# Soft mixture in groups of four tiles, two combine logits ahead of the dispatch logits, and the Gelu table loaded early

## The chip, the cores and the metric

The kernel runs on one core of a Trainium2 chip. The metric is the device time of one execution in microseconds (us), median of several runs. Four engines compute: TensorE (PE, with the loading of its weights as PEld), VectorE (DVE), ScalarE (ACT) and GpSimd (POOL). SyncE (SP) issues the DMAs. Engines wait for each other through semaphores only, and each works through its own instructions in the order in which they are written.

## The reference, cut to what matters

The model is a stack of two gated blocks on x, 8 sequences of 56 tokens with 128 features. The change touches the second of four steps, a soft mixture of experts with 512 slots:

```python
def _L0_ffn_ref(x, gamma_x, gamma_slot, slot_embeds, w1, w2):
    xn = rms_norm(x, gamma_x)
    se = rms_norm(slot_embeds, gamma_slot)
    logits = jnp.einsum('bsd,etd->bset', xn, se)
    dispatch = jax.nn.softmax(logits, axis=1)
    slots = jnp.einsum('bsd,bset->betd', xn, dispatch)
    h = jax.nn.gelu(slots @ w1, approximate=False)
    processed = h @ w2
    combine = jax.nn.softmax(logits.reshape(b, s, e * t), axis=-1)
    out = jnp.einsum('bnd,bsn->bsd', processed.reshape(b, e * t, d), combine)
    return out
...
x = x + jnp.tanh(g_xattn[0]) * _L0_xattn_ref(ctx_1024, _layernorm(x, axis=-1))
x = x + jnp.tanh(g_ffn[0]) * _L0_ffn_ref(_layernorm(x, axis=-1), ...)
x = x + jnp.tanh(g_xattn[1]) * _L1_xattn_ref(_layernorm(x, axis=-1), ctx_1024, ...)
x = x + jnp.tanh(g_ffn[1]) * _L1_ffn_ref(_layernorm(x, axis=-1), ...)
```

The first step aligns each sequence to 1500 context rows by dynamic time warping; it takes the first 170 us or so and the change leaves it as it is. The third adds two projections, the fourth is a mixture of eight experts.

## The kernel before, in words

There is no scheduler: the order on each engine is the order of the code in that engine's block. Semaphores are counted, and the eight PSUM banks and three large regions of SBUF are used again from stage to stage.

Tokens lie two sequences to a tile of 128 columns: 56 tokens of one at 0 to 55, 56 of the other at 64 to 119, TT = 4 tiles in all. The 512 slots are KS = 4 blocks of 128. The mixture goes through these stages; the lines are those of the kernel before.

- **Normalised tokens.** `transpose_tokens(2, t)` (L665) turns each tile, ACT copies it out (`tokens_out`, L492).
- **x by w1.** `xw_product(t)` (L814) multiplies the tokens by w1 into bank 1 + t, ACT copies it out (`xw_out`, L606). Since dispatch, w1 and Gelu come in that order, (dispatch x tokens) w1 is worked out as dispatch x (tokens w1).
- **Dispatch logits** (L826), slots down and tokens across: four products, one for each block of slots. DVE takes the maximum (L1213) and subtracts it (L1214), ACT takes the exponential (L614), DVE the sum (L1222) and its inverse `d_inv` (L1224).
- **Combine logits** (L832), tokens down and slots across: four products, one for each tile, into bank 1 + t where `xw_product(t)` was. DVE takes the maximum (L1219), ACT the exponential (L619).
- **Turns.** The dispatch weights are turned 16 times (L838) and copied out by ACT (L623); the combine weights are turned 16 times (L845) and copied out by DVE (L1227).
- **The tile loop**, 32 tiles, in pairs. `slot_tile(n)` gives tile n its pair of sequences t = n // 8, its sequence h = n % 2 and its block k. `hidden(n)` (L856) is the first-layer product: 56 rows of weights from the lower or the upper half of the array's rows, by h, into one of four banks. ACT applies Gelu with the scale `d_inv` (L630) into `h_s`, a ring of NHR = 4. `combined(n)` (L867) is the combination: 64 columns of weights in the left or right half of the array, by h, which adds four blocks k up in bank 0 or 1. The two tiles of a pair have different h, so they lie in different halves. All operands are fp32, and each such product shows as two matmul records.
- **After eight tiles**, so for each t: DVE copies the bank out (`z_s`, L1241), PE turns it (`by_hidden`, L879), DVE copies that (L1245), PE multiplies by w2 (`second_layer`, L888), and DVE adds the result to x (`add_soft`, L1235). For t = 0 to 2 the two PE parts are set between pairs of the loop, for t = 3 they come behind it, between the two parts of `mean_and_bias` (L908, L910) of the third step.

In the loop as written, two first-layer products are followed by the two combinations of the pair before them:

## Time and profile before

| what | value |
| --- | --- |
| median of 3 runs | 295.24 us (294.68 to 295.56) |
| the profiled execution, its own time | 295.14 us |
| its span, first to last instruction | 293.1 us |
| PE busy | 228.2 us, 78% of the span |
| DVE busy | 191.9 us, 65% |
| ACT busy | 144.3 us, 49% |
| mean granted clock of TensorE | 0.918 of full speed |
| 32 first-layer products (L856), 64 records | 18.9 us busy |
| 32 combinations (L867), 64 records | 18.2 us busy |
| 32 Gelus (L630) | 20.1 us busy, 684 ns each |

The profiled execution lies 2.0 us above its span, for what is before the first and after the last instruction, and 0.1 us under the median. Busy times of two engines overlap, so what they add up to says nothing. The records of PE overlap too: the ends of matmuls are modelled, and their starts are what to measure by.

### The profile page before, as it was taken

Reading aid. Unit: us, or ns where it says so; the run is one execution under the profiler, and the core shown is the slowest. Engines: PE = TensorE matmul, PEld = TensorE weight load, DVE = VectorE, ACT = ScalarE, POOL = GpSimd, SP = SyncE. Lnnn points to the kernel's source line nnn. Section 1 sums busy time; section 2 is a strip of 40 time slices with the busy share of each in tenths; the row PEclk is TensorE's granted clock in tenths of the full one; section 3 lists DMA queues with packets and bytes.
Section 4 is the critical chain, followed back from the end, with each engine's and each line's share of the span. In section 5 each row is a group of like instructions: output and inputs, shape, how many; then the busy total and the mean of one; then the engine's idle time right before and its main releaser. Section 6 shows DMA issues by size and latency. Waiting matters only on the chain.

```text
span 293.1 us, 4064 instructions
## 1 busy us (share of the span) xinstructions
PE 228.2 (78%) x1230; PEld 135.4 (46%) x1230; DVE 191.9 (65%) x926; ACT 144.3 (49%) x298; POOL 34.6 (12%) x35
## 2 busy tenths in 40 slices
PE   7799979878777560000079999999999999999995
PEld 7565638444442230000059964623333695545454
DVE  7588988999999968888887976901122555231125
ACT  5676959567556450000044836775544455344330
POOL 7699930000010000000000000000000000000000
PEclk9999995999999996555559999999999999999999
DMA  5999708000000016000000000000000000340001
GB/s 147 234 218 224 182 7 279 1 3 0 0 1 1 0 52 238 1 0 0 1 0 1 2 2 0 0 2 0 0 0 2 1 2 1 121 132 0 0 0 34
DMA packets 19204, 13.86 MB, mean 47 GB/s; under 512 B 1893, under 2 KB 17006, under 8 KB 19182
## 3 DMA queue, kind: packets, MB, share of 16 engines
q1 hardware_dynamic: 19182, 13.60, 17.6%
q8 instruction: 10, 0.16, 0.2%
q14 instruction: 12, 0.10, 0.1%
HBM read 13.35 MB, written 0.24 MB: 46 GB/s over the span
## 4 chain that ended last, share of the span: by engine, by line
PE 52%; DVE 33%; SPq 5%; issue 3%; ACT 2%; DMA 2%; DVEq 0%
DVE region_w L1157 9%; PE ps L959 7%; PE ps L969 7%; PE ps L867 6%; PE ps L856 5%; DVE xsq_s L1178 5%; SPq L380 5%; PE ps L792 4%; DVE xsq_s L1172 4%; PE ps L659 3%; DVE region_w L1149 3%; DVE xsq_s L1171 3%; DVE region_x L1152 3%; DVE region_x L1141 2%; DMA ctx_n<-in_ctx_dram 2%
## 5 line engine op out<-in xcount | busy, mean ns | idle before, releaser
L781 PE MATMUL ps<-keys_x,ones 128*100 128x344 f32 x4 | 2.6, 799 | 41.3 <-ACT keys_x L584 41.3
L647 ACT ACTIVATE region_x<-ps,b_t 128x448 f32<-128x448 f32 x32 | 19.8, 633 | 21.5 <-PE ps L959 19.2
L463 POOL TENSOR_TENSOR region_x<-ctx_n 100x1280 f32<-100x1280 f32 x12 | 27.8, 2320 | 5.2 <-DVE bb_n L1085 3.7
L630 ACT ACTIVATE region_d<-ps,d_inv 128x512 f32<-128x512 f32 x32 | 20.1, 684 | 16.5 <-PE ps L856 16.5
L1157 DVE TENSOR_TENSOR_SCAN region_w<-region_x,region_w 128x100 f32<-128x100 f32 x50 | 21.3, 427 | 3.5 <-ACT region_w L554 1.2
L1295 DVE SCALAR_TENSOR_TENSOR region_d<-ps,b_t,region_d 128x448 f32<-128x448 f32 x7 | 4.8, 684 | 28.0 <-PE ps L969 28.0
L1178 DVE CUSTOM_DVE_ANT_0 xsq_s<-xsq_s,region_x 128x101 f32<-128x101 f32 x70 | 18.6, 265 | 5.9 <-ACT region_x L571 2.0
L959 PE MATMUL ps<-xt_s,region_x 128*128 128x448 f32 x56 | 22.3, 541 | 0.0
L969 PE MATMUL ps<-region_x,region_w 128*128 128x448 f32 x56 | 22.2, 539 | 0.0
L560 ACT ACTIVATE region_x<-region_x,tiny 128x500 bf16<-128x500 bf16 (+2 forms) x15 | 10.3, 683 | 22.3 <-DVE region_x L1141 22.3
L584 ACT ACTIVATE keys_x<-keys,lane_sel 128x43 f32<-128x43 f32 x8 | 1.9, 317 | 38.9 <-DVE keys L1178 38.9
L1094 DVE TENSOR_REDUCE aa_n<-region_x 100x10 f32<-100x1280 f32 x12 | 17.8, 1481 | 4.3 <-POOL region_x L463 4.3
L781 PEld LDWEIGHTS ps<-keys_x,ones 128*100 128x100 f32 x4 | 1.0, 277 | 42.0 <-issue 42.0
L856 PE MATMUL ps<-region_x,region_d 56*128 56x512 f32 x64 | 18.9, 639 | 0.1
L1172 DVE TENSOR_SCALAR xsq_s<-key,keys 128x100 f32<-128x100 f32 x70 | 18.4, 263 | 0.0
L659 PE MATMUL ps<-ident,ones 128*128 128x128 f32 x108 | 17.0, 319 | 1.7 <-POOL ident L432 1.7
L867 PE MATMUL ps<-region_d 128*64 128x512 f32 x64 | 18.2, 617 | 0.1
L740 PE MATMUL ps<-region_x,neg_i 128*128 128x500 f32 (+2 forms) x22 | 11.8, 619 | 8.2 <-DVE region_w L1157 8.2
L659 PEld LDWEIGHTS ps<-ident,ones 128*128 128x128 f32 x108 | 16.3, 234 | 2.5 <-POOL ident L432 1.7
L1141 DVE TENSOR_TENSOR region_x<-region_w 128x100 bf16<-128x100 f32 x70 | 16.6, 238 | 0.0
L510 ACT ACTIVATE region_x<-ps 128x500 f32<-128x500 f32 x24 | 13.8, 583 | 5.6 <-PE ps L676 5.6
L969 PEld LDWEIGHTS ps<-region_x,region_w 128*128 128x128 f32 x56 | 10.6, 190 | 10.4 <-issue 10.4
(193 smaller groups left out, 476.8 us busy)
## 6 DMA issues: line engine op xcount, KB each, us to landing
ctx_n<-in_ctx_dram SPq DMA_DIRECT2D x24, 240.0 KB
region_x<-in_L_ffn_W_dram SPq DMA_DIRECT2D x1, 2048.0 KB, 9.3
region_d<-wt_rows SPq DMA_DIRECT2D x8, 224.0 KB, 4.5
w_s<-in_L_ffn_w_dram SPq DMA_DIRECT2D x2, 256.0 KB, 4.5
ctx_n<-in_ctx_dram SPq DMA_DIRECT2D x24, 10.0 KB
se_n<-n_L_ffn_slot_embeds_dram SPq DMA_DIRECT2D x1, 256.0 KB, 6.4
x_s<-in_x_dram SPq DMA_DIRECT2D x2, 112.0 KB
out_dram<-x_s SPq DMA_DIRECT2D x4, 56.0 KB
```

Source lines behind the costliest of these rows:

```text
L463: g.tensor_tensor(squares[0:N, u % 2, :, :, :], rows, rows, ALU.mult).then_inc(sq_up, 1)
L630: a.activation(h_s[:, n % NHR, :], bank(H_BANKS[n % 4]), ACT.Gelu, scale=d_inv[:, k, 2 * t + h:2 * t + h + 1]).then_inc(h_up, 1)
L647: a.activation(tokens(ht_s[:, e % 2, q, :]), bank(hidden_bank(n))[:, 0:B * S].rearrange("p (b s) -> p b s", b=B), ACT.Gelu, bias=b1_t[:, n ...
L659: T.matmul(bank(free_bank)[:, 0:P], ones[:, :], ident[:, :], start=True, stop=True)
L856: T.matmul(bank(H_BANKS[n % 4]), disp_t[SP * h:SP * h + S, t, k * P:(k + 1) * P], xw_s[SP * h:SP * h + S, t, :], start=True, stop=True).th ...
L867: last = T.matmul(ps[SP * h:SP * h + SP, t % 2, :], comb_t[:, k, at:at + SP], h_s[:, n % NHR, :], start=(k == 0), stop=(k == KS - 1))
L959: T.matmul(bank(hidden_bank(n))[:, 0:B * S], ew1_s[:, e, q * P:(q + 1) * P], tokens(xt_s[:, :]), start=True, stop=True).then_inc(eh_ps, 1)
L969: last = T.matmul(bank(4 + e % 2)[:, 0:B * S], ew2_s[:, e, q, :], tokens(ht_s[:, e % 2, q, :]), start=(q == 0), stop=(q == Q - 1))
L1141: v.tensor_tensor(side_r[:, ring(s), :], cost[:, s, 1:R], cost[:, s, 0:N], ALU.subtract).then_inc(gap_up, 1)
L1157: v.tensor_tensor_scan(cost[:, s + 1, 1:R], least(s, s + 1)[:, 0, :], cost[:, s + 1, 1:R], cost[:, s + 1, 0:1], ALU.min, ALU.add).then_inc ...
L1172: v.tensor_scalar(below[:, i % 2, 1:R], key4[:, :], keys[:, s + 1:s + 2], float(PATH), ALU.is_lt, ALU.mult).then_inc(below_up, 1)
L1178: v.tensor_tensor_reduce(hit[:, i % 2, :], below[:, i % 2, :], move_w[:, s, :], 1.0, 0.0, ALU.add, ALU.max, keys[:, s:s + 1]).then_inc(key ...
```

## The change

It has four parts.

1. `combine_logits(0)` and `(1)` go ahead of the dispatch logits on PE, with their maxima on DVE and their exponentials on ACT; `(2)` and `(3)` stay behind `xw_product(3)`.
2. ACT evaluates Gelu on one column (`tab_s`) directly behind the four copies of the dispatch weights, so that the load of Gelu's table stands there.
3. The first four first-layer products go between the turns of the combine weights (`combine_turned(k)`). Each waits for its own copy of dispatch weights, by `disp_up`, where the first waited for all four.
4. The loop runs in groups of HG = 4 tiles: four first-layer products, then four combinations that lag two tiles behind. The ring `h_s` has eight places and lies in `region_x`, where `disp_e` and `comb_e` were; the fourth of `H_BANKS` is bank 0 in place of 4, and the combinations add up in banks 1 and 4 in place of 0 and 1. `by_hidden` and `second_layer` for t = 0 to 2 stand behind whole groups. Since bank 4 is now the last to be copied, `mean_and_bias(1)` comes ahead of `mean_and_bias(0)`.

```diff
--- before.py
+++ after.py
@@ -77,7 +77,9 @@
...
     XT_BANKS = {2: (5, 6, 7, 0), 3: (0, 1, 2, 3), 4: (4, 5, 6, 7)}
-    H_BANKS = (5, 6, 7, 4)
+    H_BANKS = (5, 6, 7, 0)
+    SUM_BANKS = (1, 4)
+    HG = 4
     LAST_BANKS = (6, 7, 0, 1)
...
@@ -117,8 +119,8 @@
...
         comb_t = region_d[:, 2048:2048 + KS * B * SP].rearrange("p (k n) -> p k n", k=KS)
-        NHR = 4
-        h_s = region_d[:, 4096:4096 + NHR * HID].rearrange("p (r f) -> p r f", r=NHR)
+        NHR = 2 * HG
+        h_s = region_x[:, 0:NHR * HID].rearrange("p (r f) -> p r f", r=NHR)
         y_t = region_d[:, 6144:6144 + Q * B * SP].rearrange("p (q n) -> p q n", q=Q)
...
@@ -609,18 +612,24 @@
...
             tokens_out(2, 3, gam_x[:, 0:1])
+            def combine_exp(t):
+                act.wait_ge(lc_max, t + 1)
+                a.activation(comb_e[:, t, :], bank(1 + t), ACT.Exp, bias=c_nmax[:, t:t + 1],
+                             accum_out=c_sum[:, t:t + 1]).then_inc(lc_exp, 1)
+
+            combine_exp(0)
+            combine_exp(1)
             for k in range(KS):
...
                     xw_out(2 + k)
-            for t in range(TT):
-                act.wait_ge(lc_max, t + 1)
-                a.activation(comb_e[:, t, :], bank(1 + t), ACT.Exp, bias=c_nmax[:, t:t + 1],
-                             accum_out=c_sum[:, t:t + 1]).then_inc(lc_exp, 1)
+            combine_exp(2)
+            combine_exp(3)
             for t in range(TT):
...
                 a.activation(disp_t[:, t, :], bank(XT_BANKS[2][t]), ACT.Copy).then_inc(disp_up, 1)
+            a.activation(tab_s[:, :], eps[:, :], ACT.Gelu)
             act.wait_ge(d_inv_up, 1)
...
@@ -820,16 +829,21 @@
...
                     xw_product(1)
+            def combine_logits(t):
+                pe.wait_ge(xw_up, t + 1)
+                T.matmul(bank(1 + t), xt_s[:, t * P:(t + 1) * P], se_t[:, :], start=True, stop=True).then_inc(lc_ps, 1)
+
             pe.wait_ge(small_up, 3)
+            combine_logits(0)
+            combine_logits(1)
             pe.wait_ge(xt_up, 2 + TT)
...
             xw_product(3)
-            for t in range(TT):
-                pe.wait_ge(xw_up, t + 1)
-                T.matmul(bank(1 + t), xt_s[:, t * P:(t + 1) * P], se_t[:, :], start=True, stop=True).then_inc(lc_ps, 1)
+            combine_logits(2)
+            combine_logits(3)
 
...
@@ -839,32 +853,32 @@
...
 
-            pe.wait_ge(lc_exp, TT)
-            for k in range(KS):
+            def combine_turned(k):
+                pe.wait_ge(lc_exp, TT)
                 for t in range(TT):
...
                 t, h, k = slot_tile(n)
-                if k == 0 and h == 0:
-                    pe.wait_ge(disp_up, TT if n == 0 else t + 1)
-                if n == 3:
-                    pe.wait_ge(comb_up, KS)
-                if n >= 4:
-                    pe.wait_ge(h_up, n - 3)
+                if n < HG:
+                    pe.wait_ge(disp_up, n + 1)
+                elif k == 0 and h == 0:
+                    pe.wait_ge(disp_up, t + 1)
+                if n >= HG:
+                    pe.wait_ge(h_up, n - HG + 1)
                 T.matmul(bank(H_BANKS[n % 4]), disp_t[SP * h:SP * h + S, t, k * P:(k + 1) * P],
...
                 pe.wait_ge(h_up, n + 1)
-                if k == 0 and h == 0:
-                    pe.wait_ge(comb_up, KS)
-                    if t >= 2:
-                        pe.wait_ge(z_up, t - 1)
+                if t == 0 and h == 0:
+                    pe.wait_ge(comb_up, k + 1)
+                if k == 0 and h == 0 and t >= 2:
+                    pe.wait_ge(z_up, t - 1)
                 at = SP * (2 * t + h)
-                last = T.matmul(ps[SP * h:SP * h + SP, t % 2, :], comb_t[:, k, at:at + SP], h_s[:, n % NHR, :],
+                last = T.matmul(ps[SP * h:SP * h + SP, SUM_BANKS[t % 2], :], comb_t[:, k, at:at + SP], h_s[:, n % NHR, :],
                                 start=(k == 0), stop=(k == KS - 1))
...
@@ -889,18 +903,26 @@
...
 
-            for n in range(0, B * KS + 2, 2):
-                if n < B * KS:
+            for h in range(2):
+                combine_turned(2 * h)
+                if h == 0:
+                    combine_turned(1)
+                hidden(2 * h)
+                hidden(2 * h + 1)
+            combine_turned(3)
+            combined(0)
+            combined(1)
+            for g in range(1, B * KS // HG):
+                for n in range(HG * g, HG * g + HG):
                     hidden(n)
-                    hidden(n + 1)
-                if n >= 2:
-                    combined(n - 2)
-                    combined(n - 1)
-                    t, i = divmod((n - 2) // 2, KS)
-                    if t >= 1 and i == 0:
-                        by_hidden(t - 1)
-                    if t >= 1 and i == 1:
-                        second_layer(t - 1)
+                for n in range(HG * g - 2, HG * g + HG - 2):
+                    combined(n)
+                if g % 2 == 0:
+                    by_hidden(g // 2 - 1)
+                elif g >= 3:
+                    second_layer(g // 2 - 1)
+            combined(B * KS - 2)
+            combined(B * KS - 1)
 
...
@@ -916,9 +938,9 @@
...
             pe.wait_ge(csum_up, 1)
+            mean_and_bias(1)
+            by_hidden(TT - 1)
             mean_and_bias(0)
-            by_hidden(TT - 1)
-            mean_and_bias(1)
             transpose_tokens(3, 0)
...
@@ -1207,16 +1229,20 @@
...
 
+            def combine_max(t):
+                dve.wait_ge(lc_ps, t + 1)
+                v.tensor_reduce(c_nmax[:, t:t + 1], bank(1 + t), AX.X, ALU.max, negate=True).then_inc(lc_max, 1)
+
+            combine_max(0)
+            combine_max(1)
             for k in range(KS):
...
                                 ALU.subtract).then_inc(ld_sub, 1)
-
-            for t in range(TT):
-                dve.wait_ge(lc_ps, t + 1)
-                v.tensor_reduce(c_nmax[:, t:t + 1], bank(1 + t), AX.X, ALU.max, negate=True).then_inc(lc_max, 1)
+            combine_max(2)
+            combine_max(3)
             for k in range(KS):
...
@@ -1238,7 +1264,7 @@
...
                 dve.wait_ge(hy_used, 2 * KS * (t + 1))
-                v.tensor_copy(z_s, bank(t % 2)).then_inc(z_up, 1)
+                v.tensor_copy(z_s, bank(SUM_BANKS[t % 2])).then_inc(z_up, 1)
                 if t == TT - 1:
...
```

**PE, from the second pair of token transposes to the turns.** A dispatch logit is a row with `xt_s,se_t` (L826 before, L841 now), a combine logit one with `se_t,xt_s` (L832 before, L834 now), x by w1 is L814 and now L823. Before:

```order
L665 MATMUL ps<-ident,xn_s 128x128 x2
L826 MATMUL ps<-xt_s,se_t 128x448 x4
L814 MATMUL ps<-w_s,xt_s 128x512 x2
L832 MATMUL ps<-se_t,xt_s 128x512 x4
L838 MATMUL ps<-ident,region_x 128x128 x16
```

and now, on the same engine at the same place:

```order
L674 MATMUL ps<-ident,xn_s 128x128 x2
L834 MATMUL ps<-se_t,xt_s 128x512 x2
L841 MATMUL ps<-xt_s,se_t 128x448 x4
L823 MATMUL ps<-w_s,xt_s 128x512 x2
L834 MATMUL ps<-se_t,xt_s 128x512 x2
L852 MATMUL ps<-ident,region_x 128x128 x16
```

Two of the four combine logits stand ahead of the dispatch logits.

**PE, the turns of the combine weights and the start of the tile loop.** Before, L845 are the turns, L856 first-layer products, L867 combinations, L879 `by_hidden`:

```order
L845 MATMUL ps<-ident,region_x 128x128 x16
L856 MATMUL ps<-region_x,region_d 128x512 x4
L867 MATMUL ps<-region_d 64x512 x2
L856 MATMUL ps<-region_x,region_d 128x512 x2
L867 MATMUL ps<-region_d 64x512 x2
L856 MATMUL ps<-region_x,region_d 128x512 x2
L867 MATMUL ps<-region_d 64x512 x2
```

and now, where L859 are the turns, L870 first-layer products, L881 combinations, L893 `by_hidden`:

```order
L859 MATMUL ps<-ident,region_x 128x128 x8
L870 MATMUL ps<-region_x,region_d 128x512 x2
L859 MATMUL ps<-ident,region_x 128x128 x4
L870 MATMUL ps<-region_x,region_d 128x512 x2
L859 MATMUL ps<-ident,region_x 128x128 x4
L881 MATMUL ps<-region_x,region_d 64x512 x2
L870 MATMUL ps<-region_x,region_d 128x512 x4
L881 MATMUL ps<-region_x,region_d 64x512 x4
L870 MATMUL ps<-region_x,region_d 128x512 x4
L881 MATMUL ps<-region_x,region_d 64x512 x4
L893 MATMUL ps<-ident,region_d 128x128 x4
```

First-layer products and combinations came two and two; behind the head they come four and four, and the first four products stand among the turns.

**ACT, from the token copies to the Gelus.** Before:

```order
L492 ACTIVATE xt_s<-ps,gam_x 128x128 x2
L614 ACT_TABLE_LOAD
L614 ACTIVATE region_x<-region_x 128x8x56
L606 ACTIVATE region_x<-ps 128x512
L614 ACTIVATE region_x<-region_x 128x8x56
L606 ACTIVATE region_x<-ps 128x512
L614 ACTIVATE region_x<-region_x 128x8x56 x2
L619 ACTIVATE region_x,c_sum<-ps,c_nmax 128x512 x4
L623 ACTIVATE region_d<-ps 128x512 x4
L630 ACT_TABLE_LOAD
L630 ACTIVATE region_d<-ps,d_inv 128x512 x32
```

and now:

```order
L495 ACTIVATE xt_s<-ps,gam_x 128x128 x2
L617 ACT_TABLE_LOAD
L617 ACTIVATE region_x,c_sum<-ps,c_nmax 128x512 x2
L624 ACTIVATE region_x<-region_x 128x8x56
L609 ACTIVATE region_x<-ps 128x512
L624 ACTIVATE region_x<-region_x 128x8x56
L609 ACTIVATE region_x<-ps 128x512
L624 ACTIVATE region_x<-region_x 128x8x56 x2
L617 ACTIVATE region_x,c_sum<-ps,c_nmax 128x512 x2
L631 ACTIVATE region_d<-ps 128x512 x4
L632 ACT_TABLE_LOAD
L632 ACTIVATE tab_s<-eps 128x1
```

Two of the combine exponentials moved ahead of the dispatch exponentials, and the second table load stands before the one-column Gelu.

## Rows read from the trace of the kernel before

**Rows 1.** The page's slices: TensorE's granted clock in 40 equal slices, in tenths.

```profile
PEclk9999995999999996555559999999999999999999
```

**Rows 2.** The chain that ended last, in order: start us, length us, what (records).

```profile
188.94 1.15 PE ps L856 x4
190.11 1.28 ACT L630
...
195.87 1.06 PE ps L856 x4
196.93 1.01 PE ps L867 x4
...
202.07 0.59 PE ps L879 x4
...
204.73 1.09 PE ps L888 x8
...
226.77 2.42 PE ps L867 x8
```

**Rows 3.** Timeline of PE, the head: start us, length us, line, operands, records [idle before].

```profile
175.62 0.59 PE L665 MATMUL ps<-ident,xn_s 128*128 128x128 f32 x2
176.91 3.25 PE L826 MATMUL ps<-xt_s,se_t 128*128 128x448 f32 x8 [0.70 <-ACT xt_s L492]
...
181.71 3.60 PE L832 MATMUL ps<-se_t,xt_s 128*128 128x512 f32 x8
185.15 1.91 PE L838 MATMUL ps<-ident,region_x 128*128 128x128 f32 x16
```

**Rows 4.** Timeline of ACT, from the copies of x by w1 to the first Gelus.

```profile
175.66 0.60 ACT L606 ACTIVATE region_x<-ps 128x512 f32<-128x512 f32 x1 [0.26 <-PE ps L814]
...
176.79 1.28 ACT L614 ACT_TABLE_LOAD   x1
...
182.49 1.04 ACT L614 ACTIVATE region_x<-region_x 128x448 f32<-128x448 f32 x2
...
186.07 0.69 ACT L619 ACTIVATE region_x<-ps,c_nmax 128x512 f32<-128x512 f32 x1
...
186.75 2.05 ACT L623 ACTIVATE region_d<-ps 128x512 f32<-128x512 f32 x4
...
191.41 2.42 ACT L630 ACTIVATE region_d<-ps,d_inv 128x512 f32<-128x512 f32 x4
```

**Rows 5.** Timeline of DVE over the logits: first maximum, last subtraction, last combine maximum.

```profile
177.94 0.62 DVE L1213 TENSOR_REDUCE d_max<-ps 128x8 f32<-128x448 f32 x1 [2.12 <-PE ps L826]
...
182.17 0.62 DVE L1214 TENSOR_TENSOR region_x<-ps,d_max 128x448 f32<-128x448 f32 x1
...
185.35 0.69 DVE L1219 TENSOR_REDUCE c_nmax<-ps 128x1 f32<-128x512 f32 x1 [0.17 <-PE ps L832]
```

**Rows 6.** Timelines of PE, ACT and DVE: products and their Gelus, combinations and DVE's copy.

```profile
193.73 1.13 PE L856 MATMUL ps<-region_x,region_d 56*128 56x512 f32 x4
194.89 1.27 ACT L630 ACTIVATE region_d<-ps,d_inv 128x512 f32<-128x512 f32 x2 [1.06 <-PE ps L856]
...
208.88 1.08 PE L867 MATMUL ps<-region_d 128*64 128x512 f32 x4
210.10 0.69 DVE L1241 COPY region_d<-ps 128x512 f32<-128x512 f32 x1 [3.89 <-PE ps L867]
```

**Rows 7.** Timeline of PE in narrow windows: tiles that follow one of their own kind.

```profile
189.87 1.02 PE L856 MATMUL ps<-region_x,region_d 56*128 56x512 f32 x2
...
226.70 1.08 PE L867 MATMUL ps<-region_d 128*64 128x512 f32 x4
...
227.61 1.02 PE L867 MATMUL ps<-region_d 128*64 128x512 f32 x2
```

**Rows 8.** Stretches: length, PE busy us (records), granted clock, DMA share, GB/s.

```profile
36.00:44.00 8.00, 5.83 (x42) 0.99 0.07 11
44.00:50.50 6.50, 6.50 (x33) 0.50 0.88 307
```

More of the change, by code:

```diff
@@ L144, in gated_stack @@
         eps = sb("eps", [P, 1])
+        tab_s = sb("tab_s", [P, 1])
         vr = sb("vr", [P, 2, TT])
```

## The prediction, written before the changed kernel ran

> **What bounds the kernel now.** I read the clock first. Of the 40 slices, those of the mixture (173 to 234 us, slices 24 to 32) are all at 9 or more, the higher of the two levels, 2.4 GHz [rows 1], so durations here compare with each other. Then the chain that ended last: from 188.94 us on it is PE nearly without a break, two first-layer products of 1.06 us and two combinations of 1.01 us in turn, with 0.59 us for a `by_hidden` and 1.09 us for a `second_layer` between them [rows 2]. ACT is in the chain once, with the table load at 190.11 us. So in the tile loop only PE's own time counts; ahead of it, PE, DVE and ACT hand over to each other, and what ends last has to be followed step by step. I write the start of a step as it is now, and then as it will be.
>
> **Part 1, combine logits ahead.** PE sits idle for 0.70 us before the dispatch logits, since these want all token tiles [rows 3]. A combine logit takes 0.86 us (eight passes from 181.71 to 185.15 us make 3.44, so 0.43 a pass [rows 3]). `combine_logits(0)` wants only what is there when the transposes of 175.62 us have run, at about 176.0, and `combine_logits(1)` the copy of x by w1 that ends at 176.26 (175.66 plus 0.60 [rows 4]), when PE is still at the first. So the dispatch logits start at 176.0 + 1.72 = 177.72 in place of 176.91, 0.81 later, and 1.72 us are gone behind them. If PE alone counted, the dispatch turns would start 0.91 earlier than 185.15, at 184.24.
>
> Two others are queued behind the moved steps. On ACT the Exp table is in at 176.79 + 1.28 = 178.07; the two combine exponentials take 0.86 each (the copies start 0.68 behind the last of them, one more read of the sum included [rows 4]) and end at 179.8. The first dispatch exponential was waiting for DVE, and DVE starts its first maximum 1.03 behind the first dispatch logit [rows 3, 5], so at 178.75; two combine maxima of 0.69 are done by 178.7. Everything on DVE up to the last subtraction (now until 182.79 [rows 5]) shifts by 0.81, to 183.60, and so do the last dispatch exponentials on ACT (until 183.53 now [rows 4], then 184.34) and the copies of `xw_product(2)` and `(3)` between them. The last copy holds `combine_logits(3)` back by about 0.1 us. The turns want the last exponential: 184.4. I take **184.4, a gain of 0.75 us**. The last combine maximum starts 1.07 behind its logit (185.35 now); with a logit at 183.46 it ends at 185.22, the last combine exponential starts at 185.25 against 186.07, and the copies of the dispatch weights run from 185.93 to 187.98 (186.75 and 2.05 now [rows 4]).
>
> **Part 2, the Gelu table.** The load now waits until the first products are there, 190.11, and Gelus run from 191.41 [rows 2, 4]. It will start right behind the copies and end at 187.98 + 1.28 = 189.26. A Gelu of one column has no row; it lies between nothing and the 0.58 us by which Gelus of 512 columns follow each other (four in 2.42 us [rows 4]). I take 0.15, nearer to nothing for its one column, and the first Gelu starts at 189.4; at 0.58 it would cost 0.4 more. Without it the load would start behind the first products (188.2, below) and end at 189.5. So this edit alone is worth 0.1 us at most; it is the order of part 3 that makes the load early.
>
> By the Trainium skill ("ScalarE: Activation LUTs", section "What ACT_TABLE_LOAD costs") a switch costs 1.28 us for the load and 1.38 more for a drain. The rows show the load, and the next ACTIVATE 0.02 us behind it (190.11 + 1.28, then 191.41 [rows 2, 4]); no drain is seen. With a drain the first Gelu would come at 190.8 and the tile loop 1.3 us later than below; that is rival D.
>
> **Part 3, first products among the turns.** From 184.4: 16 dispatch turns of 0.11 us to 186.15, eight combine turns to 187.0. The first product waits for one copy of dispatch weights and the second for two, 185.93 + 1.02 plus a hand-over, 187.1. Then 1.06 (188.2), four turns as long as a `by_hidden`, 0.59 (188.75), two products (189.8), four turns (190.4). The first combination can go at 190.4. The second wants the second Gelu: 189.4 + 0.58 + 0.69 and a hand-over, 190.7. It lasts as long by itself as a pair side by side, 1.01 [rows 2], so tile 4 is at 191.7 in place of 193.73 [rows 6]. **The head gains 2.0 us**, 0.75 of it from part 1. It is bounded by 2.3 (if ACT didn't hold the second combination) and by 0 (if some hand-over that I placed beside PE ends last after all).
>
> **Part 4, groups of four.** A pair costs 1.06 or 1.01 us [rows 2], while two passes of 512 columns make 0.86. The 0.2 and 0.15 above that come with the change from products to combinations and back, when loading weights isn't hidden. Inside a kind the trace shows the gap gone: at the start, where three products run one after the other, the third begins 0.93 behind the first pair (188.94 to 189.87 [rows 2, 7]), and at the end of the loop the third combination 0.91 behind its pair (226.70 to 227.61 [rows 7]). So four products make 1.06 + 0.86 = 1.92, four combinations 1.01 + 0.86 = 1.87, a group 3.79 in place of 4.14. Seven groups: **minus 2.45 us**.
>
> Does anything come to wait? Take a group that starts at 0. Its first Gelu starts at 1.16 (193.73 to 194.89 [rows 6]), the second ends at 1.16 + 0.58 + 0.69 = 2.43, and the second pair of combinations wants it at 1.92 + 0.91 = 2.83: 0.4 us to spare. The fourth Gelu ends at 3.6, and the product that uses its bank again comes at 3.79 + 0.93. ACT needs 2.3 of 3.79. `by_hidden` is closer: the eighth tile of its t is in the first pair of combinations, DVE's copy starts 1.22 behind that pair (208.88 to 210.10) and takes 0.69 [rows 6], so it is in at 1.92 + 1.96 = 3.88 and PE wants it at 3.79. **Plus 0.1 us, three times: 0.3.** `second_layer` has a group between. The end of the loop now has two combinations more, 2.42 for four, which wait for the last Gelus [rows 2]; then `second_layer` lies ahead of the last pair, which costs 1.01, and the other pair is in the sum of groups already: 2.42 - 2.02 = **minus 0.4**. The three `by_hidden` and three `second_layer` stay as long as they are. Behind the loop nothing shortens: `mean_and_bias(1)` fills the wait for the last copy as `(0)` did, and the fourth step starts as much earlier.
>
> **Sum.** 2.0 + 2.45 - 0.3 + 0.4 = 4.55, say 4.6 us. The profiled execution would take 295.14 - 4.6 = 290.5; it lies 0.1 under the median, so 290.6.
>
> **Rivals.**
> - B, no gain inside a group. The trace has each case once and never four tiles in both halves of the array. If the second pair costs 1.06 and 1.01 again, 2.45 are lost, the 0.3 at `by_hidden` isn't paid: 292.8. Against it stands that both rows agree.
> - C, the head gives nothing or half, since ACT or DVE ends last: two combine exponentials (1.7 us) stand ahead of the dispatch exponentials, and by my count ACT, DVE and PE arrive within 0.2 us of each other. 291.6 to 292.6.
> - D, a drain at each switch of tables, as above: 291.9.
> - E, the Gelus of a group start only when all four products are done, at 2.05 in place of 1.16. The second pair of combinations then waits until 3.37, 0.5 late, seven times: 294.4, no change by what can be told. Against it: each product signals by itself, and now the Gelu starts 0.03 behind its pass.
> - F, slower: the clock. PE busy 5.83 of 8.00 us at 0.99 was followed by 6.5 us at 0.50, the lower level, 1.2 GHz [rows 8]. If a new wait in the head brings such a fall, its cost is half its length, 3.3 us for one like this; from 9.2 us on at the lower level the kernel is slower than before, and with two such stretches it takes 290.6 + 6.5 = 297.1. Against it: PE is idle for less in the new head than in the old one.
>
> **How the numbers follow.** My forecast 0.75 (290.0 to 291.3, with the head 1.4 to 2.3 and the groups 2.2 to 2.9), B 0.08, C 0.08, D 0.02, E 0.02, F 0.02, and 0.03 for more than 5.2 us gained. Leaving out less than 2 in 10, the range has to take in half of C and not B: 289.9 to 292.2. A difference of 0.3%, 0.9 us, is about what a measurement of this kernel can tell. Faster by more than that: all but E and F, 0.95; within it 0.03; slower 0.02.
>
> **What would show it.** Right: dispatch logits at about 177.7 us, dispatch turns at 184.4, first Gelu at 189.4 and the first group of four products at 191.7; four products in 1.92 and four combinations in 1.87 start to start; PE waits of some 0.1 us for `z_s` before `by_hidden` and none for ACT; the last pair of combinations at about 223.4 and all behind it 4.6 earlier. Wrong: idle time of PE before combinations that ACT ended (E), pairs inside a group 1.0 apart (B), dispatch turns behind 184.9 (C), more than 0.1 us between the table load and the Gelu (D), or a granted clock under 0.9 in slices 24 to 32 (F).

## The result, and the profile after

| | before | changed kernel |
| --- | --- | --- |
| median of the runs | 295.23 us (294.68 to 295.56, 4 runs) | 290.99 us (290.76 to 291.49, 4 runs) |
| ratio, with its 95% interval | | 0.9853 (0.984 to 0.9867) |
| profiled execution: time, span | 295.14, 293.1 us | 291.17, 289.2 us |
| second pair of token transposes | 175.62 us | 176.22 us |
| from there to tile 4 of the loop | 18.11 us | 16.15 us |
| from there to the end of the span | 117.5 us | 113.0 us |

The changed kernel is 4.2 us faster by the medians. The forecast was 290.6 us, with a range of 289.9 to 292.2.

The two profiled executions differ ahead of the change too: the same pair of token transposes stands 0.60 us later in the changed kernel, though nothing ahead of it was changed. So I measure everything in the mixture from that pair (its row in PE's timeline, the first of [rows 3] and of the rows below). By that measure the gain is 117.5 - 113.0 = 4.5 us, and the distance repeats: a second profile of the changed kernel gives the same 16.15 us to tile 4 and 113.0 to the end, while whole times scatter by half a us and more.

The head of the mixture in PE's timeline of the changed kernel, which answers to [rows 3]: start us, length us, line, operands, records, idle before.

```profile
176.22 0.58 PE L674 MATMUL ps<-ident,xn_s 128*128 128x128 f32 x2
176.64 1.89 PE L834 MATMUL ps<-se_t,xt_s 128*128 128x512 f32 x4
178.36 3.17 PE L841 MATMUL ps<-xt_s,se_t 128*128 128x448 f32 x8
181.37 1.88 PE L823 MATMUL ps<-w_s,xt_s 128*128 128x512 f32 x4
183.09 2.07 PE L834 MATMUL ps<-se_t,xt_s 128*128 128x512 f32 x4
184.99 1.93 PE L852 MATMUL ps<-ident,region_x 128*128 128x128 f32 x16
...
187.83 1.13 PE L870 MATMUL ps<-region_x,region_d 56*128 56x512 f32 x4
```

The first two combine logits (L834) fill the place where PE waited 0.70 us for the token copies. The dispatch logits (L841) start 2.14 behind the transposes against 1.29 before, so 0.85 later, and the dispatch turns (L852) 8.77 behind against 9.53, so 0.76 earlier. The first product of the tile loop (L870) follows at 187.83, between the turns. The weight loads (PEld) of the last combine logit and of the first dispatch turn show what released them, ACT's last copy of x by w1 (L609) and its last dispatch exponential (L624):

```profile
184.03 0.30 PEld L834 LDWEIGHTS ps<-se_t,xt_s 128*128 128x128 f32 x2 [0.65 <-ACT region_x L609]
184.96 1.73 PEld L852 LDWEIGHTS ps<-ident,region_x 128*128 128x128 f32 x16 [0.63 <-ACT region_x L624]
```

ACT's timeline from there to the Gelus, which answers to [rows 4]:

```profile
186.59 2.05 ACT L631 ACTIVATE region_d<-ps 128x512 f32<-128x512 f32 x4
188.66 1.28 ACT L632 ACT_TABLE_LOAD   x1
189.95 0.20 ACT L632 ACTIVATE tab_s<-eps 128x1 f32<-128x1 f32 x1
190.06 2.40 ACT L639 ACTIVATE region_x<-ps,d_inv 128x512 f32<-128x512 f32 x4
```

The load follows the copies at once. The one-column Gelu comes 0.01 behind the load, and the first real one 0.11 behind the start of that. Here is what PE does with it, on the first groups: the first combinations, then the first group of four products and what follows.

```profile
191.13 1.31 PE L881 MATMUL ps<-region_x,region_d 128*64 128x512 f32 x4
192.37 1.99 PE L870 MATMUL ps<-region_x,region_d 56*128 56x512 f32 x8
193.53 2.42 ACT L639 ACTIVATE region_x<-ps,d_inv 128x512 f32<-128x512 f32 x4 [1.06 <-PE ps L870]
```

Tile 4 starts at 192.37, 16.15 behind the transposes; before it was 193.73 [rows 6], 18.11 behind. The second Gelu ends at 190.06 + 0.58 + 0.69 = 191.33, and the second combination, which takes 1.01, ends 1.04 behind that: it is ACT that tile 4 still waits for. The Gelus of the group start 1.16 behind its first product, as in the kernel before, and not when the group is complete.

The chain that ended last in the changed kernel, which answers to [rows 2]: start us, length us, what (records). "issue" is waiting for nothing that the profile shows.

```profile
192.44 1.92 PE ps L870 x8
194.35 1.87 PE ps L881 x8
196.22 1.92 PE ps L870 x8
198.14 1.87 PE ps L881 x8
200.01 0.03 issue
200.03 0.66 PE ps L893 x4
200.69 1.92 PE ps L870 x8
...
218.69 0.62 PE ps L893 x4
...
223.10 1.09 PE ps L902 x8
224.19 1.06 PE ps L881 x4
```

Four products take 1.92 us and four combinations 1.87, where a pair took 1.06 and 1.01. ACT is not in this part of the chain at all. Before the first `by_hidden` (L893) PE waits: that one takes 0.03 + 0.66 in place of 0.59. What it waits for is DVE's copy (L1267), as the timeline of PEld says:

```profile
200.03 0.42 PEld L893 LDWEIGHTS ps<-ident,region_d 128*128 128x128 f32 x4 [0.91 <-DVE region_d L1267]
```

Loading weights shows where the gap between the kinds comes from. Between two products on the full array of different shape and operands (L841 and L823) PE loads the new weights ahead, at 181.00 for a product at 181.37. At a change from combinations to `second_layer` (L902) the loading stands idle for 0.81 us and starts together with the product, though it waits for no other engine:

```profile
181.00 0.19 PEld L823 LDWEIGHTS ps<-w_s,xt_s 128*128 128x128 f32 x1 [0.19 <-issue]
...
204.40 0.97 PEld L902 LDWEIGHTS ps<-w_s,region_d 128*128 128x128 f32 x8 [0.81 <-issue]
```

The granted clock in the mixture is at the higher level (2.4 GHz) throughout, as before; the page's slices show 9 in all of slices 24 to 32:

```profile
PEclk9999995999999997555559999999999999999999
```

### The profile page after: what moved, and what is told of

It is laid out like the page before. It is cut to its first block, busy times and chain, and to the rows that moved or that the text cites. A ratio compares the mean times of both kernels' runs of the same rounds, so it can differ in the third digit from the quotient of the medians.

```text
span 289.2 us, 4063 instructions
## 1 busy us (share of the span) xinstructions
PE 224.0 (77%) x1230; PEld 135.5 (47%) x1230; DVE 192.0 (66%) x926; ACT 143.5 (50%) x299; POOL 34.6 (12%) x35
## 4 chain that ended last, share of the span: by engine, by line
PE 50%; DVE 37%; SPq 6%; issue 4%; DMA 2%; ACT 1%; DVEq 0%
DVE region_w L1179 9%; PE ps L981 7%; PE ps L991 7%; DVE xsq_s L1200 6%; PE ps L870 5%; PE ps L881 5%; SPq L383 5%; DVE xsq_s L1194 4%; PE ps L801 4%; DVE xsq_s L1193 4%; DVE region_w L1171 3%; DVE region_x L1174 3%; DVE region_x L1163 2%; DMA ctx_n<-in_ctx_dram 2%; PE ps L699 2%
## 5 line engine op out<-in xcount | busy, mean ns | idle before, releaser
L639 ACT ACTIVATE region_x<-ps,d_inv 128x512 f32<-128x512 f32 x32 | 19.3, 687 | 13.4 <-PE ps L870 13.4
L870 PE MATMUL ps<-region_x,region_d 56*128 56x512 f32 x64 | 16.2, 618 | 0.0
L881 PE MATMUL ps<-region_x,region_d 128*64 128x512 f32 x64 | 15.9, 606 | 0.0
```

Source lines behind the costliest of these rows:

```text
L639: a.activation(h_s[:, n % NHR, :], bank(H_BANKS[n % 4]), ACT.Gelu, scale=d_inv[:, k, 2 * t + h:2 * t + h + 1]).then_inc(h_up, 1)
L870: T.matmul(bank(H_BANKS[n % 4]), disp_t[SP * h:SP * h + S, t, k * P:(k + 1) * P], xw_s[SP * h:SP * h + S, t, :], start=True, stop=True).th ...
L881: last = T.matmul(ps[SP * h:SP * h + SP, SUM_BANKS[t % 2], :], comb_t[:, k, at:at + SP], h_s[:, n % NHR, :], start=(k == 0), stop=(k == KS ...
```

## The experiments

The theory under test is the prediction's: PE's own time ends last in the loop, and changing between products and combinations is what costs there; in the head the dispatch turns come earlier by the order of the logits, and from there on ACT's table load and PE's first products are coupled. The rival for the loop was that waits on Gelus, not changes of kind, were taken away; for the head, that one of the edits does it all. A theory that the whole is a sum asks for experiments that undo one part each.

In all of them "distance to tile 4" and "to the end" are counted from the second pair of token transposes, as above.

| kernel | median us | to tile 4 | to the end of the span |
| --- | --- | --- | --- |
| before | 295.23 | 18.11 | 117.5 |
| changed | 290.99 | 16.15 | 113.0 |
| changed, run again beside merge, head and all | 290.87 | 16.15 | 113.0 |
| no_logits | 291.59 | 16.90 | 113.7 |
| no_table | 291.69 | 16.44 | 113.2 |
| turns_first | 290.81 | 16.15 | 113.0 |
| turns_no_table | 291.92 | 17.31 | 114.1 |
| groups_only | 292.78 | 18.06 | 114.8 |
| pairs | 293.63 | 16.16 | 115.6 |
| late_gelu | 295.22 | 16.85 | 117.6 |
| late_turn | 290.72 | 16.16 | 112.8 |
| merge | 290.19 | 16.15 | 112.4 |
| head | 290.63 | 16.03 | 112.8 |
| all | 290.09 | 16.03 | 112.2 |

The kernel before was run beside them too: its median was 296.34 us beside the kernels from no_logits to turns_no_table, 295.83 beside groups_only, pairs, late_gelu and late_turn, and 295.58 beside the rest; 295.23 is from the lot in which it was compared with the changed kernel. So medians of different lots can't be compared to some tenths, and the readings below rest on the distances, each from one trace, the one to the end good to 0.1 us. The changed kernel itself (290.87 beside 295.58, ratio 0.9831, 0.9815 to 0.9847) was expected so:

> The changed kernel itself, beside the three below: 291.0 us, 112.9 us from the second pair of token transposes to the end.

**Part 1 undone.** All four combine logits, with their maxima and exponentials, behind those of dispatch.

```diff
-            combine_logits(0)
-            combine_logits(1)
             pe.wait_ge(xt_up, 2 + TT)
...
-            combine_logits(2)
-            combine_logits(3)
+            for t in range(TT):
+                combine_logits(t)
```

> The changed kernel with part 1 undone: all four combine logits, their maxima and exponentials behind those of dispatch. My theory (the dispatch turns start 0.76 us earlier by part 1, and all behind them is shifted by it): 0.75 us slower than the changed kernel, 291.75 us against before's 295.2. Rival (ACT's Gelu path hides it): 291.0. In the trace: dispatch turns 9.5 us behind the second pair of token transposes, against 8.8 in the changed kernel.

PE's timeline of this kernel, the same columns:

```profile
175.76 0.58 PE L672 MATMUL ps<-ident,xn_s 128*128 128x128 f32 x2
177.05 3.25 PE L837 MATMUL ps<-xt_s,se_t 128*128 128x448 f32 x8 [0.70 <-ACT xt_s L495]
...
185.28 1.91 PE L848 MATMUL ps<-ident,region_x 128*128 128x128 f32 x16
```

The wait of 0.70 is back and the dispatch turns stand 9.52 behind the transposes, as in the kernel before. Tile 4 is 0.75 later than in the changed kernel, the end 0.7. Part 1 is worth 0.75 us, all of it passed on.

**Parts 2 and 3, one and both undone.** The one-column Gelu left out (no_table, turns_no_table), and the first four products behind all turns of the combine weights (turns_first, turns_no_table).

```diff
-            a.activation(tab_s[:, :], eps[:, :], ACT.Gelu)
...
-            for h in range(2):
-                combine_turned(2 * h)
-                if h == 0:
-                    combine_turned(1)
-                hidden(2 * h)
-                hidden(2 * h + 1)
-            combine_turned(3)
+            for k in range(KS):
+                combine_turned(k)
+            for n in range(HG):
+                hidden(n)
```

> The changed kernel without the one-column Gelu. My theory: the load starts when the first products are there, about 0.3 us later than with it, and the one-column Gelu's own 0.1 us is gone, so the tile loop starts 0.2 us later: 291.2 us. Rival (the early load is what made the head faster): 1.0 to 1.3 us slower, 292.1 us.

> The changed kernel with the first four products behind all turns of the combine weights, the early table load kept. My theory: PE would be at the first combination at about 190.6 on the changed kernel's clock, and the second combination still waits for the second Gelu at 191.36, so nothing changes: 291.0 us. Rival (products among the turns are what made the head faster): 1.0 us slower, 292.0.

> Both undone: first products behind the turns and no early load. My theory: the load can start only when the first product is there, at about 189.8 on the changed kernel's clock, the first Gelu at 191.1 in place of 190.06: 1.0 us slower than the changed kernel, 292.0 us. So each of the two edits alone would give nearly all that both give. Rival (they add up): the sum of what the two kernels that undo one of them lose.

ACT's timeline of no_table, the table load and the Gelus:

```profile
189.29 1.28 ACT L638 ACT_TABLE_LOAD   x1 [0.39 <-PE ps L869]
190.59 2.42 ACT L638 ACTIVATE region_x<-ps,d_inv 128x512 f32<-128x512 f32 x4
```

and of turns_no_table, with PE's first combinations:

```profile
189.55 1.28 ACT L638 ACT_TABLE_LOAD   x1 [1.26 <-PE ps L869]
...
191.58 1.65 PE L880 MATMUL ps<-region_x,region_d 128*64 128x512 f32 x4 [1.25 <-ACT region_x L638]
```

Without the one-column Gelu the load waits for the first product: 0.39 us where the products stand among the turns, 1.26 where they stand behind them, and in the second case PE then waits 1.25 for the Gelu. Tile 4 moves by 0.29 for the one edit, by nothing for the other, by 1.16 for both. So they don't add up: either of them takes nearly the whole wait away. With the early load in place the order of turns and products is worth nothing; without it, it is worth 17.31 - 16.44 = 0.87. The median of no_table, 0.7 above the changed kernel's and 0.9 above that of turns_first, which ran beside it, says more than its 0.3 in the trace; its runs reach from 290.77 to 292.07, so the median can't tell 0.3 from 0.9.

**Part 4 alone.** The kernel with the head of before (logits, load and turns) and the loop in groups.

```diff
-            combine_logits(0)
-            combine_logits(1)
...
-            a.activation(tab_s[:, :], eps[:, :], ACT.Gelu)
...
-            for h in range(2):
-                combine_turned(2 * h)
...
+            for k in range(KS):
+                combine_turned(k)
+            for n in range(HG):
+                hidden(n)
```

> Only part 4 of the change: logits, table load and turns as in the kernel before. My theory: tile 4 starts where it starts before (18.1 us behind the second pair of token transposes), and the loop is as in the changed kernel: 2.0 us slower than that, 293.0. Rival (head and loop depend on each other): any other number.

Tile 4 is where it was before (18.06 against 18.11), and from tile 4 to the end it is 96.8 us, as in the changed kernel (96.8) and against 99.4 before. Part 4 is worth 2.6 us and doesn't hang on the head.

**Part 4 undone.** The head and the ring of eight kept, the loop in pairs.

```diff
-            for g in range(1, B * KS // HG):
-                for n in range(HG * g, HG * g + HG):
-                    hidden(n)
-                for n in range(HG * g - 2, HG * g + HG - 2):
-                    combined(n)
+            for n in range(HG, B * KS, 2):
+                hidden(n)
+                hidden(n + 1)
+                combined(n - 2)
+                combined(n - 1)
```

> The changed kernel with the tile loop in pairs again (two first-layer products, two combinations), head and ring of eight kept. My theory: the change between the two kinds costs 0.2 and 0.15 us, so each four tiles cost 4.14 in place of 3.79, 2.45 us in all, 0.25 of waits before by_hidden are saved, 0.4 comes back at the last pair, which waits for its Gelus: 2.6 us slower than the changed kernel, 293.6. Rival (the gain came from waits on Gelus that grouping took away): no gap between kinds in this kernel, as fast as the changed one.

Its chain, start, length and what:

```profile
192.15 1.06 PE ps L870 x4
193.21 1.01 PE ps L881 x4
```

The same start of tile 4, and the old 2.07 for two tiles: 115.6 - 113.0 = 2.6 us. This kernel keeps the ring of eight in its new place, the new banks and the new order behind the loop, so the 2.6 us are the order of products and combinations alone. The chain has no wait in these lines in either kernel, so it isn't a wait on Gelus that the groups took away. The rival falls.

**Has ACT room in a group?** Each Gelu waits until all four products of its group are there.

```diff
-                act.wait_ge(h_ps, n + 1)
+                act.wait_ge(h_ps, (n // HG + 1) * HG)
```

> The changed kernel, each Gelu waiting until all four products of its group are there. My theory: the second Gelu of a group has 0.4 us to spare and now comes 0.9 to 1.0 later, so the second pair of combinations waits 0.55 us in each of seven groups, and the first group loses 0.6: 4.4 us slower than the changed kernel, 295.4. Rival (ACT is off the path, as its share of busy time says): 0.6 slower at most, 291.6.

Timelines of PE, ACT and PEld in one group:

```profile
196.44 1.99 PE L870 MATMUL ps<-region_x,region_d 56*128 56x512 f32 x8
...
198.36 2.54 PE L881 MATMUL ps<-region_x,region_d 128*64 128x512 f32 x8
198.50 2.42 ACT L639 ACTIVATE region_x<-ps,d_inv 128x512 f32<-128x512 f32 x4 [1.96 <-PE ps L870]
...
199.82 0.19 PEld L881 LDWEIGHTS ps<-region_x,region_d 128*64 128x64 f32 x2 [0.39 <-ACT region_x L639]
200.82 0.42 PEld L893 LDWEIGHTS ps<-ident,region_d 128*128 128x128 f32 x4 [0.81 <-DVE region_d L1267]
```

The Gelus start 2.06 behind the group's first product in place of 1.16, the four combinations take 2.46 in place of 1.87 (198.36 to 200.82), and the kernel is 4.6 us slower to the end: the gain of the whole change is gone, with not one instruction added. Its chain has 2.46 in all seven groups: 7 x 0.59, 0.70 for the later tile 4, less the 0.23 of waits before `by_hidden`, which are hidden here, make the 4.6. The Gelus come 0.90 later and PE waits 0.59, so the second Gelu of a group has 0.3 us to spare in the changed kernel, and that is all; ACT's share of busy time, 50%, doesn't show it.

**The wait before `by_hidden`.** `by_hidden` behind the next group's products, `second_layer` a group later.

```diff
                 for n in range(HG * g, HG * g + HG):
                     hidden(n)
+                if g % 2 and g >= 3:
+                    by_hidden(g // 2 - 1)
                 for n in range(HG * g - 2, HG * g + HG - 2):
                     combined(n)
-                if g % 2 == 0:
-                    by_hidden(g // 2 - 1)
-                elif g >= 3:
-                    second_layer(g // 2 - 1)
+                if g % 2 == 0 and g >= 4:
+                    second_layer(g // 2 - 2)
+                if g == B * KS // HG - 1:
+                    second_layer(TT - 2)
```

> The changed kernel with by_hidden for t = 0 to 2 moved behind the next group's four products, and second_layer a group later. My theory: PE's wait for the copy before by_hidden is gone, 0.1 us three times: 290.75. Rival: the waits are moved, or the change of kind costs more there: 291.0 or above.

Its chain around the first of them:

```profile
199.94 1.92 PE ps L870 x8
201.86 0.59 PE ps L893 x4
202.44 1.87 PE ps L881 x8
```

0.59 without a wait. The end is 0.2 nearer, as the three waits said (0.10, 0.10 and 0.03 by the chain of the changed kernel).

**Fewer changes of kind for the same matmuls.** As late_turn, and `second_layer` for t = 0 and 1 directly behind the `by_hidden` of the next t; DVE's order follows.

```diff
                 if g % 2 and g >= 3:
                     by_hidden(g // 2 - 1)
+                    if g >= 5:
+                        second_layer(g // 2 - 2)
...
-                if t < TT - 1:
-                    add_soft(t)
-                if t == 1:
+                if 1 <= t < TT - 1:
+                    add_soft(t - 1)
+                if t == TT - 2:
                     variances(0)
+                    add_soft(t)
```

> The changed kernel with by_hidden behind the next group's first products, as in late_turn, and second_layer for t = 0 and 1 directly behind the by_hidden of the next t, so that PE changes its kind of work twice less often for the same matmuls. My theory (each change of kind costs about 0.15 to 0.2 us): 0.2 from the waits and 0.35 from the changes, 112.35 us from the second pair of token transposes to the end, 290.45. Rival (only waits count, not changes of kind): 112.7 as in late_turn, 290.75.

Its chain at one of the two places:

```profile
207.77 1.92 PE ps L870 x8
209.68 0.59 PE ps L893 x4
210.27 0.89 PE ps L902 x8
211.16 1.87 PE ps L881 x8
```

`second_layer` (L902) takes 0.89 here, where it follows another product of the full array, and 1.09 in the changed kernel, where it follows combinations. Twice 0.2 is the 0.4 by which merge lies under late_turn. Together 0.6 us to the end and 0.7 by the medians. This is the most direct sight of what a change of kind costs: the same eight matmuls, 0.2 us less.

That is the length of one weight load. The loads of the four kinds in the kernel before: busy us and mean ns of one, then the idle time before them and what ended it.

```profile
L856 PEld LDWEIGHTS ps<-region_x,region_d 56*128 56x128 f32 x64 | 5.2, 185 | 8.9 <-ACT region_d L630 4.6 <-issue 3.2 <-DVE region_d L1227 0.9
L888 PEld LDWEIGHTS ps<-w_s,region_d 128*128 128x128 f32 x32 | 3.9, 191 | 2.4 <-issue 2.4
L867 PEld LDWEIGHTS ps<-region_d 128*64 128x64 f32 x64 | 3.6, 135 | 12.9 <-ACT region_d L630 7.6 <-issue 5.3
L879 PEld LDWEIGHTS ps<-ident,region_d 128*128 128x128 f32 x16 | 1.7, 141 | 2.6 <-issue 2.4 <-DVE region_d L1241 0.2
```

A first-layer pair takes 1.06 = 0.86 + 0.20 with a load of 0.19, a `second_layer` 1.09 = 0.89 + 0.20 with 0.19, a pair of combinations 1.01 = 0.86 + 0.15 with 0.14, and a `by_hidden` 0.59 = 4 x 0.11 + 0.15 with 0.14. So at each change one load stands in PE's path that is hidden otherwise. The four agree to 0.01 us; no run makes a load longer or shorter to test it.

**A faster head, which failed.** All turns first, and DVE in place of ACT copies the last two tiles of dispatch weights.

```diff
             for t in range(TT):
+                if t >= 2:
+                    continue
                 act.wait_ge(disp_ps, t + 1)
...
             v.reciprocal(d_inv[:, :, :], d_sum[:, :, :]).then_inc(d_inv_up, 1)
+            for t in (2, 3):
+                dve.wait_ge(disp_ps, t + 1)
+                v.tensor_copy(disp_t[:, t, :], bank(XT_BANKS[2][t])).then_inc(disp_up_v, 1)
```

> The changed kernel with all turns ahead of the first products and the last two copies of dispatch weights on DVE, ahead of its copies of the combine weights. My theory (in the changed kernel ACT's two copies, table load and Gelus hold back the second combination): ACT reaches the first Gelu 1.0 us earlier, when the first product is there, and PE then goes from the turns to tile 4 without a wait, 15.55 us behind the second pair of token transposes in place of 16.15: 0.6 us faster, 290.4. Rival (DVE's copies, two more of 0.6 us, end last): no faster than 291.0.

Timelines of ACT and PE:

```profile
187.26 1.28 ACT L635 ACT_TABLE_LOAD   x1
188.28 1.99 PE L873 MATMUL ps<-region_x,region_d 56*128 56x512 f32 x8
188.56 0.20 ACT L635 ACTIVATE tab_s<-eps 128x1 f32<-128x1 f32 x1
189.50 2.42 ACT L642 ACTIVATE region_x<-ps,d_inv 128x512 f32<-128x512 f32 x4 [0.74 <-PE ps L873]
190.24 1.65 PE L884 MATMUL ps<-region_x,region_d 128*64 128x512 f32 x4
```

Counted from the transposes at 175.79, the table is in 12.75 us behind them, against 13.72 in the changed kernel; yet the first Gelu gains only 0.13, since it now waits 0.74 for the first product, which I had put behind all turns. I had taken away ACT's part of the coupling and given PE's part back. DVE's copies did not end last: the first product starts 1.87 behind the turns' start, with no wait in its row. Tile 4 gained 0.12 of the 0.6 expected. Products among the turns with DVE's copies would be the version to try; it was not run.

**Both.** The edits of merge and of head in one kernel.

> merge and head together. My theory: they lie in different stretches of PE's path and add up, 1.15 us faster than the changed kernel: 289.85, against before's 295.2. Rival: the earlier start of the loop meets another wait, 290.2 or above.

112.2 us to the end against 113.0, of which merge has 0.6 and head 0.2: they do add up, but there is little from the head, so the 1.15 us expected became 0.8. The median is 290.09 us beside 295.58 for the kernel before (ratio 0.9808, 0.9793 to 0.9824) and 290.87 for the changed kernel, 0.8 us faster than that.

## Why the prediction was right

**The bound.** The chain was read rightly: in the loop only PE's own time counts, before and after. The groups' lengths, 1.92 and 1.87, came out as worked out, from one place each at which three products, or two combinations and a third, had run one after the other, and the cause that the prediction gave, loading weights that isn't hidden at a change, is what the rows show (0.19 and 0.14 us a load). pairs and groups_only give 2.6 us for part 4 from two sides, against 2.45 - 0.3 + 0.4 = 2.55.

**Part 1.** Dispatch logits 0.85 later and turns 0.76 earlier, against 0.81 and 0.75. The count that ACT, DVE and PE arrive together held: by the rows of PEld above `combine_logits(3)` did wait for the last copy of x by w1, and the turns for the last dispatch exponential. Rival C, in which one of them ends last by more, didn't happen.

**Parts 2 and 3.** The head gains 18.11 - 16.15 = 1.96 us, against 2.0. Its shares were right in sum and half right in kind. The early load by itself was to be worth 0.1 us; no_table shows 0.29: the first product stands 11.61 behind the transposes where 11.5 was worked out, the load that waits for it comes 0.2 later than I had it (189.29, 12.82 behind, against 188.2, 12.6 behind), and the one-column Gelu holds ACT for 0.11 where I took 0.15. More important, I wrote that it is the order of part 3 that makes the load early. turns_first shows that this order is worth nothing once the load is there. They are two ways to nearly the same 1.2 us, and I had only compared each with the other in place.

**No drain.** In the changed kernel the one-column Gelu starts 0.01 us behind the load (188.66 + 1.28, then 189.95), and the load itself 0.02 behind the last copy, so rival D, the 1.38 us drain of the Trainium skill ("ScalarE: Activation LUTs", section "What ACT_TABLE_LOAD costs"), is out for this kernel.

**The waits.** Three times 0.1 was 0.10, 0.10 and 0.03. The 0.4 us that a Gelu has to spare was 0.1 too much: late_gelu delays the second one by 0.90 and PE waits 0.59 in each group, so 0.3 were to spare. In the changed kernel that costs nothing. That was rival E built on purpose, and it gives 295.2, against the 294.4 of the rival, which had left out the first group (tile 4 is 0.7 later there).

**The size.** The sum was 4.55, said as 4.6 us, and 4.5 came out between the transposes and the end: by the experiments 0.75 for part 1, 1.16 for parts 2 and 3 and 2.6 for part 4. The median lies 0.4 us above the forecast, inside the range. The mixture accounts for 0.1 of it. The profiled execution lies 0.7 above its forecast, and 0.6 of that is ahead of the mixture, in the 176 us that the change doesn't touch; there executions of one kernel differ too (176.22 and 175.95 us in the two profiles of the changed kernel). When both kernels ran again beside each other the medians were 4.7 apart: whether the median comes out at 4.2 or 4.7 is chance, the 4.5 us in the traces are not.

## What to carry to other kernels

Where TensorE alternates between products that use the array in different ways (row halves, column halves, all of it), count the changes of kind as well as the products, and use free PSUM banks and ring places to run several of a kind in a row. Then work out how early each consumer's input must be there: here the combinations still lag by two tiles only, and that leaves 0.3 us. (Whether the ring needed eight places was not run.) Before taking a wait away, name the two things that must both have happened (here a table load and a first product): speeding one of them, or both by different edits, gains only once. And measure small effects from a mark inside the trace just ahead of the change, not by whole times.

## What the runs showed of the hardware that was not expected

- A change of kind on TensorE costs 0.15 to 0.2 us, between products on 56 rows, combinations on 64 columns and products on the full array alike: 1.06 against 0.86 for a pair, 1.09 against 0.89 for a `second_layer`. That is one weight load (0.14 or 0.19 us), which starts together with its product there. A change of shape and operands on the full array doesn't cost it: eight passes of 448 columns (L841) take 3.01 us up to the first of 512 (L823), and that one's weights are loaded 0.37 us ahead. The Trainium skill ("TensorEngine Tiling (Array Packing)", section "Tiling Modes") says that changing the tiling mode drains TensorE, without a number. The rows agree in so far as nothing is loaded ahead across such a change; a drain by itself they don't show, and more than the one load isn't lost.
- Four fp32 tiles of 512 columns, two in each half of the array, run in 1.92 us, so 0.86 us for a further pair, which is the time of a single one on the full array (0.86). That was forecast, but the kernel before never ran four.
- A Gelu of one column takes 0.20 us by its row and holds up the next ACTIVATE by 0.11 us.
